# Four-layer graph network: 25 of the second layer's 1616 source tiles fetched row by row by SyncE

### Which function is being tuned?

```python
def _L1_gnn_ref(fea, edges, Wlin, blin, gamma, beta, Wg, bg):
    ...
    h = x @ Wg.T
    ...
    src = jnp.concatenate([edges[0], self_idx])
    dst = jnp.concatenate([edges[1], self_idx])
    deg = jax.ops.segment_sum(jnp.ones_like(dst, dtype=h.dtype), dst, num_segments=n)
    dinv = jnp.where(deg > 0, jax.lax.rsqrt(deg), 0.0)
    norm = dinv[src] * dinv[dst]
    msgs = norm[:, None] * h[src]
    out = jax.ops.segment_sum(msgs, dst, num_segments=n) + bg
    return jax.nn.log_softmax(out, axis=1)
...
x = _layernorm(x + _L0_gnn_ref(...), axis=-1)
x = _layernorm(x + _L1_gnn_ref(...), axis=-1)
x = _layernorm(x + _L2_gnn_ref(...), axis=-1)
x = _layernorm(x + _L3_gnn_ref(...), axis=-1)
```

### What was edited?

Every fourth round, from round 4 to round 100, GpSimd leaves out the gather of tile 7 (the last of the second group). SyncE instead issues 128 transfers of one row of 512 bytes each. The source numbers of these tiles come as one more input, `src_fetched`; VectorE turns them into byte offsets at the layer's start, and SyncE loads 32 at a time into registers, four times for a tile, two of them after each load of edge types. The rows go to one of two buffers, `rows_in`, and TensorE reads the tile from there when all 128 have landed. A buffer's transfers wait until TensorE is done with the tile that it held before. Nothing else in the other layers is changed.

```diff
@@ -17,6 +17,7 @@
 BF16 = mybir.dt.bfloat16
 I32 = mybir.dt.int32
 U32 = mybir.dt.uint32
+U8 = mybir.dt.uint8
 ALU = mybir.AluOpType
 ACT = mybir.ActivationFunctionType
 AX = mybir.AxisListType
@@ -65,6 +66,9 @@
 SP_CAP = 20.0
 TW = 5660
 PACE, LAG = 62, 60
+EVERY, AT, ROW_B = 4, 7, 4 * P
+FETCHED = tuple(range(EVERY, NR, EVERY))
+NF, LOAD = len(FETCHED), 32
 FILLED = -(-E // (P * KT))
 
 
@@ -453,6 +457,25 @@
         def all_padding(i, b):
 
             return isinstance(i, int) and i * SLOTS + b >= FILLED
+
+        row_regs = [nc.sync.alloc_register(f"row_offset{j}") for j in range(LOAD)]
+
+        def fetched(narrow, i, b, k):
+
+            return narrow and i in FETCHED and b * KT + k == AT
+
+        def gathered(narrow, i, b):
+
+            return KT * (i + 1) - (sum(f <= i for f in FETCHED) if narrow and b == AT // KT else 0)
+
+        def fetch_rows(sp, table, offsets, rows_in, landed, q, part):
+
+            at = slice(part * LOAD, (part + 1) * LOAD)
+            sp.load(row_regs, offsets[q:q + 1, at])
+            for e, reg in enumerate(row_regs):
+                first = sp.snap(reg, min_val=0, max_val=(NP - 1) * ROW_B)
+                sp.dma_start(rows_in[at.start + e:at.start + e + 1, q % 2, :].bitcast(U8),
+                             table.rearrange("n f -> (n f)").bitcast(U8)[bass.ds(first, ROW_B)].unsqueeze(0)).then_inc(landed[q % 2], 16)
 
         def first_node(engine, tile):
             return engine.value_load(first_i[0:1, bass.ds(tile, 1)], min_val=0, max_val=N)
@@ -1232,6 +1255,7 @@
 
 
 
+        off_ld, off_ready, row_landed = sem("gcn_offset_loads"), sem("gcn_offsets"), sems("gcn_rows_fetched", 2)
         gath, oh_done, agg, acc_step = sems("gcn_gathered", DEEP), sem("gcn_onehot"), sem("gcn_sums"), sem("gcn_added")
         ty_ready, ty_done, rel_mm, rel_kept, rel_stored = (sem("gcn_edge_types"), sem("gcn_type_onehot"), sem("gcn_rel_product"), sem("gcn_rel_kept"),
                                                            sems("gcn_rel_stored", 2))
@@ -1252,6 +1276,7 @@
         A = Arena(PM, A.at + KT * 3 * P, T * H2)
         st = A.take(NT, 6)
         bg = A.take(P)
+        rows_in, offsets = A.take(2, P), A.take(P, parts=NF, dtype=I32)
         A = Arena(rows, P, 3 * P)
         w = {k: A.take(NT) for k in ("diff", "var", "mean2", "rstd", "shift")}
         mx, nmx, sums, lse = (asd[:, :, :].rearrange("p t h -> p (t h)")[:, j * NT:(j + 1) * NT] for j in range(4))
@@ -1302,6 +1327,7 @@
                 def load_types(n):
                     sp.dma_start(types, a["rel_pack"][n].unsqueeze(1).to_broadcast([KINDT, NREL, 4 * P])).then_inc(ty_ready, 16)
 
+                sp.dma_start(offsets, a["src_fetched"]).then_inc(off_ld, 16)
                 for j in range(KINDT):
                     sp.dma_start(rel[j * NREL:(j + 1) * NREL, :], a["L2_gnn_rel_scale"]).then_inc(rel_ld, 16)
                 load_types(0)
@@ -1315,19 +1341,36 @@
                 sp.wait_ge(hp, 4)
                 for j in range(3):
                     sp.dma_start(tyrow[32 * j:32 * j + NTYPE, :], a["type_row"][0].partition_broadcast(NTYPE)).then_inc(tr_ld, 16)
-                for n in range(RELP - 1):
-                    sp.wait_ge(ty_done, n + 1)
-                    load_types(n + 1)
+
+                def program(narrow):
+                    for n in range(RELP - 1):
+                        sp.wait_ge(ty_done, n + 1)
+                        load_types(n + 1)
+                        q = 2 * n // EVERY
+                        if not narrow or q >= NF:
+                            continue
+                        if q >= 2 and 2 * n % EVERY == 0:
+                            sp.wait_ge(agg, SLOTS + FETCHED[q - 2] * SLOTS + AT // KT + 1)
+                        for h in range(2):
+                            fetch_rows(sp, tab1_d, offsets, rows_in, row_landed, q, 2 * n % EVERY + h)
+
+                sp.wait_ge(off_ready, 1)
+                either(sp, program)
                 sp.wait_ge(end_ld, 16)
 
             @block.gpsimd
             def _(pool):
-                for n in range(FILLED):
-                    if n >= DEEP:
-                        pool.wait_ge(agg, n - DEEP + 1 + SLOTS)
-                    for k in range(KT):
-                        pool.indirect_dma_start(out=g[n % DEEP][:, k, :], out_offset=None, in_=tab1_d,
-                                                in_offset=bass.IndirectOffsetOnAxis(ap=src_idx[:, n * KT + k:n * KT + k + 1], axis=0)).then_inc(gath[n % DEEP], 16)
+                def program(narrow):
+                    for n in range(FILLED):
+                        if n >= DEEP:
+                            pool.wait_ge(agg, n - DEEP + 1 + SLOTS)
+                        for k in range(KT):
+                            if fetched(narrow, n // SLOTS, n % SLOTS, k):
+                                continue
+                            pool.indirect_dma_start(out=g[n % DEEP][:, k, :], out_offset=None, in_=tab1_d,
+                                                    in_offset=bass.IndirectOffsetOnAxis(ap=src_idx[:, n * KT + k:n * KT + k + 1], axis=0)).then_inc(gath[n % DEEP], 16)
+
+                either(pool, program)
 
             @block.tensor
             def _(pe):
@@ -1393,11 +1436,16 @@
                             pe.wait_ge(acc_step, i + 7)
                         for b in range(SLOTS):
                             if not all_padding(i, b):
-                                pe.wait_ge(gath[par * SLOTS + b], 16 * KT * (j + 1))
+                                left_out = sum(f <= i and f % 2 == par for f in FETCHED) if narrow and b == AT // KT else 0
+                                pe.wait_ge(gath[par * SLOTS + b], 16 * (KT * (j + 1) - left_out))
                             if not narrow:
                                 sum_bank_free(pe, acc_step, i, b, narrow)
                             for k in range(KT):
                                 row_, o = g[par * SLOTS + b][:, k, :], oh[:, par, b * KT + k, :]
+                                if fetched(narrow, i, b, k):
+                                    q = FETCHED.index(i)
+                                    pe.wait_ge(row_landed[q % 2], 16 * P * (q // 2 + 1))
+                                    row_ = rows_in[:, q % 2, :]
                                 if narrow:
                                     m = nc.tensor.matmul(PS[par][:, 0, 0:P], row_, o, start=b + k == 0, stop=b + k == SLOTS + KT - 2)
                                 else:
@@ -1573,6 +1621,8 @@
                     s.link(dve.tensor_scalar(oh8b, tyrow, type_of, None, ALU.is_equal))
                     assert 4 + s.n == TYPE_STEPS, s.n
 
+                dve.wait_ge(off_ld, 16)
+                dve.tensor_scalar(offsets, offsets, float(ROW_B), None, ALU.mult).then_inc(off_ready, 1)
                 dve.memset(tyrow, 0).then_inc(hp, 1)
                 dve.memset(type_of, -1.0).then_inc(hp, 1)
                 dve.memset(T8b, 0.0).then_inc(hp, 1)
@@ -2582,6 +2632,7 @@
         "tile_marks": _np.concatenate([spread(v, 1) for v in (dst[::P], edges(i["dst"], N, 1)[P - 1::P], dst[P - 1::P], edges(i["dst"], N, -1)[::P],
                                                              _np.repeat(dst[::RW], ROUND))], axis=1),
         "dst_rows": spread(dst, P), "dst_prev_rows": spread(edges(i["dst"], N, -1), P), "dst_next_rows": spread(edges(i["dst"], N, 1), P),
+        "src_fetched": _np.stack([edges(i["src"], 0).reshape(T, P)[f * ROUND + AT] for f in FETCHED]).astype(_np.int32),
         "w_et": by_tile(edges(i["edge_weight"], 0)), "rel_pack": _np.concatenate([edges(i["edge_type_16"], 0), _np.zeros(RELP * 2 * RW - EP, _np.int32)]).reshape(RELP, 2, KINDT, 2 * P).transpose(0, 2, 1, 3).reshape(RELP, KINDT, 4 * P),
         "attrT": edges(i["edge_attr_50"], 0).T, "type_row": nodes(i["node_type_8"]).reshape(1, NP),
         "att_src": i["L0_gnn_att_src"].reshape(P), "att_dst": i["L0_gnn_att_dst"].reshape(P),
```

### What did one profiled run look like?

How to read it: one execution, slowest core, us unless ns; L and a number is a source line. 1 busy time by engine, 2 the same in 40 slices (tenths; PEclk the granted TensorE clock), 3 DMA queues, 4 the chain that set the end, 5 groups by cost and what they waited for, 6 DMA issues and landing times. The chain is left out here.

```text
span 8472.4 us, 85501 instructions
## 1 busy us (share of the span) xinstructions
PE 5177.3 (61%) x26257; PEld 4207.6 (50%) x26257; DVE 4554.0 (54%) x11204; ACT 1884.6 (22%) x3020; POOL 6148.3 (73%) x6469
## 2 busy tenths in 40 slices
PE   4555555555444444444466666566647888887887
PEld 3545554555343444343355555555545555555555
DVE  6666766676311111211277777777774555555554
ACT  0010110011100000000100000000036566666665
POOL 5777777776577777777677777777736777777776
PEclk6666666666555555555577777777778788888887
DMA  5333333332222222222255555555522222222222
GB/s 182 113 114 111 115 110 115 110 115 90 72 67 65 68 66 70 68 65 70 72 166 167 165 163 164 164 165 165 164 73 77 74 73 75 73 76 73 75 73 63
DMA packets 391845, 878.63 MB, mean 104 GB/s; under 512 B 133437, under 2 KB 201848, under 8 KB 373368
## 3 DMA queue, kind: packets, MB, share of 16 engines
q0 software_dynamic: 232128, 536.89, 22.3%
q1 hardware_dynamic: 141130, 315.14, 11.3%
q10 hardware_dynamic: 18112, 20.84, 0.7%
HBM read 839.95 MB, written 32.45 MB: 103 GB/s over the span
## 5 line engine op out<-in xcount | busy, mean ns | idle before, releaser
L2340 POOL DMA_INDIRECT TMP<-schnet_table,src_idx x1612 | 1547.4, 960 | 527.7 <-issue 490.6
L748 POOL DMA_INDIRECT PM<-gat_table,src_idx x1612 | 1532.3, 951 | 543.5 <-issue 486.7
L1702 POOL DMA_INDIRECT PM<-hgt_kv_table,src_idx x1612 | 1524.2, 946 | 531.4 <-issue 463.6
L1329 POOL DMA_INDIRECT PM<-gcn_table,src_idx x1000 | 946.4, 946 | 304.7 <-issue 303.8
L1402 PE MATMUL ps<-TMP,PM 128*128 128x128 f32 x2008 | 496.2, 425 | 690.5 <-DMA PM<-gcn_table,src_idx 685.6
L1500 DVE TENSOR_TENSOR AC<-AC,ps 128x128 f32 x101 | 29.1, 288 | 1628.7 <-PE ps L1402 1628.7
L1402 PEld LDWEIGHTS ps<-TMP,PM 128*128 128x128 f32 x2008 | 427.9, 315 | 764.8 <-DMA PM<-gcn_table,src_idx 639.8
L835 PE MATMUL ps<-PM 128*128 128x139 f32 x3232 | 761.7, 425 | 66.6 <-DVE PM L993 66.4
L1329 POOL DMA_INDIRECT TMP<-gcn_table,src_idx x612 | 577.4, 944 | 273.0 <-issue 186.2
L835 PEld LDWEIGHTS ps<-PM 128*128 128x128 f32 x3232 | 719.7, 319 | 73.0 <-DVE PM L993 72.6
L2370 PE MATMUL ps<-PM 128*128 128x128 f32 x3232 | 544.6, 322 | 343.0 <-DVE PM L2465 246.3
(11 more groups left out here) (389 smaller groups left out, 8708.5 us busy)
## 6 DMA issues: line engine op xcount, KB each, us to landing
PM<-local_dst_row SPq DMA_DIRECT2D x101, 1024.0 KB
PM<-local_dst_row SPq DMA_DIRECT2D x202, 512.0 KB, 3.8
PM<-in_attrT SPq DMA_DIRECT2D x101, 400.0 KB
PM<-gat_table,src_idx POOLq DMA_INDIRECT x1612
PM<-hgt_kv_table,src_idx POOLq DMA_INDIRECT x1612, 2.9
TMP<-schnet_table,src_idx POOLq DMA_INDIRECT x1612
PM<-gcn_table,src_idx POOLq DMA_INDIRECT x1000, 2.4
PM<-in_rel_pack SPq DMA_DIRECT2D x51, 256.0 KB
```

What stands on the lines that cost most here:

```text
L748: pool.indirect_dma_start(out=g[:, par, t, 0:TAB0], out_offset=None, in_=tab0_d, in_offset=bass.IndirectOffsetOnAxis(ap=src_idx[:, i * ROU ...
L1329: pool.indirect_dma_start(out=g[n % DEEP][:, k, :], out_offset=None, in_=tab1_d, in_offset=bass.IndirectOffsetOnAxis(ap=src_idx[:, n * KT ...
L1702: pool.indirect_dma_start(out=g[:, par, t, 0:2 * P], out_offset=None, in_=kv_d, in_offset=bass.IndirectOffsetOnAxis(ap=src_idx[:, i * ROUN ...
L2340: pool.indirect_dma_start(out=g[:, b, k, :], out_offset=None, in_=tab3_d, in_offset=bass.IndirectOffsetOnAxis(ap=src_idx[:, (i * SLOTS + b ...
```

### How long did it take before?

| | |
|---|---|
| time, median of 3 runs | 8474.49 us (8473.69 to 8476.86) |
| the profiled execution's own time | 8474.16 us |
| its span | 8472.4 us |
| GpSimd (POOL) busy | 6148.3 us, 73% |
| TensorE (PE) busy | 5177.3 us, 61% |
| VectorE (DVE) busy | 4554.0 us, 54% |
| ScalarE (ACT) busy | 1884.6 us, 22% |
| gathers of the second layer (L1329) | 1000 into PM, 946.4 us busy, and 612 into TMP, 577.4 us busy |
| TensorE's granted clock over the span | 0.689 |

### What happened to the run time?

The edit hardly moved the run time (+0.31%).

| | before | after |
|---|---|---|
| time, median of 27 runs each | 8477.15 us (8470.73 to 8481.39) | 8506.22 us (8477.66 to 8512.73) |
| ratio to before | | 1.0031, 95% interval 1.0025 to 1.0037 |
| span of the profiled execution | 8472.4 us | 8502.6 us (its time 8504.42 us) |
| second layer's gathers | 1612 | 1587 |
| start of the last of them | 4179.6 us | 4176.9 us |

The kernel became slower by 0.31%, some 29 us. Four of the 27 runs after the change took 8477.7 to 8485.5 us; no trace of such a run was kept, so what they spared stays open. In the profiled executions 30.2 us are between the spans, and the third layer begins 30.3 us later, the second only 0.8 us: nearly the whole difference arises in the second layer. The third layer keeps its pace (1612 gathers from 4221.2 to 6235.2 us before, from 4251.5 to 6265.5 us after).

The account below looks back on a forecast made before the run. GpSimd's gathers were taken to set the second layer's pace; 25 fewer at 1.249 us spare 31.2 us, 8474.5 - 31.2 = 8443.3 us, with SyncE's added work hidden in its wait. Predicted: 8445 us, range 8438 to 8500 us.

Parts of the forecast that it names:

- a gather costs 1.249 us and all of it lies on the path: Second layer, GpSimd: 0.944 us held plus 0.305 us idle per gather; 25 left out spare 31.2 us.
- SyncE's sum for a pair of rounds: SyncE, second layer: 64 row transfers at 0.45 us take 29 us, which fits into its wait for VectorE.
- the other side: SyncE: offset loads and register arithmetic make rows 0.7 us, pairs 47 us, kernel about 8800 us; slower by over 0.2%: 0.25.
- the wait of 38 us: SyncE, second layer: waits 1904.1 us for VectorE in 50 waits, 38 us in each 40 us pair of rounds.

### Why was the prediction wrong?

**The cause.** The prediction was 8445 us, by 25 gathers less on the path; the kernel took 8506 us. Fetching the tiles turned SyncE from an engine with little to do into the slowest one of the layer. Its work for a pair of rounds is two loads of 32 offsets at 7.0 us, 64 rows at 0.393 us (25.1 us) and a load of types (0.65 us), 39.8 us by these terms and 40.28 us as the trace has it. The gathers, 25 fewer, need 39.3 us for a pair. Behind by about 1 us a pair, after a late start, SyncE issues its last rows at 4209.9 us, and TensorE can't finish the layer before they land. With all 3200 row transfers but one load of offsets instead of 100, a pair takes SyncE 26 us and the kernel 8451.0 us; with 12 tiles instead of 25 and loads of 16 offsets, 20.8 us and 8461.8 us. Both are faster than the kernel before, 8476.2 us on the same chip.

**That a gather costs 1.249 us and all of it lies on the path** was right: 12 tiles fetched in time, every eighth round, gave 14.5 us for 15.0 us, and with all 25 gathers left out but only two tiles fetched, so that SyncE had hardly anything to do, it was 29.6 us for 31.2 us.

**The step that failed is SyncE's sum for a pair of rounds: "at 0.45 us 64 take 29 us, which fits".** The rows were sized a little too high: 25.1 us were measured. But the two loads of 32 offsets had no term in the sum at all; only the sentence on the other side spoke of them. They take 14 us of a pair, 35%. None of the rows that the sum was made from holds a load of registers, and the profile doesn't count such a load as busy time, so no total there shows it. The trace of the kernel before holds such loads all the same, SyncE's loads of one register in other layers:

```profile
L458 SPq TENSOR_LOAD <-first_i x202: 264/272/466, 70.9 to 6198.4; - x101
```

At 0.272 us for a register two loads of 32 would be 17.4 us, an estimate somewhat too high, but with the 29 us of rows it makes 46 us, far over the wait of 38 us. The Trainium skill has a figure too: "Runtime: NRT & Kernel Launch", section "Instruction fetch mechanics", states about 200 ns for each register, even in bulk. This trace agrees, with 219 ns in loads of 32 and 3749 / 16 = 234 ns in loads of 16, though the page speaks of loads from HBM and here they come from an on-chip tile. By the page's figure two loads would be 12.8 us, an estimate, and with the 29 us of rows 41.8 us, over the wait of 38 us as well; with the 25.1 us measured a pair would be some 38.6 us, with hardly a margin against 39.3 us.

**The limit that the sum was compared with was of the kernel before.** It was SyncE's wait of 38 us in a pair of 40 us. A change that speeds up the gathers also shortens the time in which SyncE's work has to be done: a pair of gathers is now 39.3 us. This alone decided nothing, since loads and rows as measured, 39.1 us, are over 38 us too. And SyncE begins its first rows only at 2201.9 us, 35 us after GpSimd's first gather, so its first tile is already late, by 13.6 us.

**The mechanism on the other side was named, its size was not.** As the strongest way to a slower kernel the prediction said that loads of offsets and register arithmetic raise a row to 0.7 us, a pair to 47 us and the kernel to 8800 us. With the loads and the types in it a row costs 40.28 / 64 = 0.63 us: just enough to fall behind, by an amount that 50 pairs add up.

**Where the time went.** The loss isn't spread over the 25 tiles. TensorE waits 13.6 us for the first fetched tile, 30.2 us for the 13th and 30 to 33 us for those after it. In the changed kernel (start us, us, what, then the idle time before it and what ended it), the first, the 13th, and GpSimd just after the 14th:

```profile
2275.12 0.80 PE L1450 MATMUL ps<-TMP,PM 128*128 128x128 f32 x2 [13.56 <-DMA PM<-gcn_table]
...
3235.52 0.80 PE L1450 MATMUL ps<-TMP,PM 128*128 128x128 f32 x2 [30.24 <-DMA PM<-gcn_table]
...
3317.37 0.94 POOL L1370 DMA_INDIRECT TMP<-gcn_table,src_idx  x1 [1.49 <-PE ps L1450]
```

The 13.6 us are mostly the late start: SyncE's first two pairs run from 2194.0 to 2274.1 us, and TensorE was ready for the tile at 2275.12 - 13.56 = 2261.6 us. After it each of 48 pairs adds 40.28 - 39.34 = 0.94 us, 45 us in all. While TensorE waits, eight group buffers let GpSimd run ahead, and this soaks up some 30 us. What is more holds GpSimd up, from 3317 us on, in 11 waits that add 26.5 us, and its gathers end only 3.5 us sooner relative to their start instead of 31.2 us. The last fetched tile belongs to round 100, the last round, and behind it nothing is left that could absorb the wait. TensorE's operations at the layer's end:

```profile
4174.40 3.36 PE L1450 MATMUL ps<-TMP 128*128 128x128 f32 x14 [0.23 <-DVE TMP L1529]
4211.13 0.80 PE L1450 MATMUL ps<-TMP,PM 128*128 128x128 f32 x2 [33.37 <-DMA PM<-gcn_table]
4211.72 1.91 PE L1450 MATMUL ps<-TMP 128*128 128x128 f32 x8
```

These 33.4 us are in the open. With the 26.5 us of GpSimd they make 59.9 us, and late start and lag together gave 13.6 + 45 = 58.6 us. In the third layer's start it reads so: 33.0 us more between the last gather and the third layer's first (4251.5 - 4176.9 = 74.6 us, 41.6 us before), less the 3.5 us kept, make 29.5 us; the second layer's start was 0.8 us later, and that is the 30.3 us. With this one tile gathered again and the other 24 fetched, the kernel took 8478.8 us, level with before (ratio 1.000, 0.999 to 1.001).

**Late edge types are a consequence, not a second cause.** They stand in the same queue behind the rows; the waits for them, 429.1 us on VectorE, go with the lateness. That no other engine would have been held up by them alone wasn't tried.

### What carries over to other kernels?

Before work is moved to an idle queue, write down everything that its instructions need there, register loads and moves included, and compare the sum for one period with the period after the change, not before it: here a sum 1 us over it was a loss, since the lateness adds up over the periods. A late start adds to it, and only a queue that is faster than the period can make it up. A unit of work that is asked for late and used in the last round has no slack behind it; look at the last one first. Leaving it where it was took back the loss here, but gained nothing. When a wait in the trace is long, but buffers lie between it and the engine that sets the pace, read its price from the stretch of that engine, not from the sum of the waits: 654 us of waits cost some 60 us here, the 31 us not gained and the 29 us lost. And when an experiment takes out the transfers that a load feeds, count the loads in its trace: with the transfers of 23 tiles, 92 of 100 loads were gone too.

### What did the runs show of the hardware?

A load of offsets from a tile in SBUF to SyncE's registers took 7.0 us for 32 and 3.75 us for 16, so from 32 to 16 at a time a register costs about the same, 219 and 234 ns. A load of one register took SyncE 272 ns in the kernel before. A transfer of one row of 512 bytes with its offset in a register took SyncE 0.225 us to issue, and 0.393 us in all with its two moves and the gaps. The register loads show in no engine's busy time: in the chart of waits and issues SyncE only seems to pause, or to wait for TensorE (138.9 us), and the line of the load has to be asked for to see why.
